# ScalarE copies the up tile, GpSimd multiplies: the hidden product of a fused AdaLN and FFN kernel

## The chip, the cores and the metric

The kernel runs on one core of a Trainium2 chip. Its engines are TensorE (PE in the profile, its weight loads PEld), VectorE (DVE), ScalarE (ACT), GpSimd (POOL) and SyncE (SP, which here only issues DMAs). Each engine works through its own instruction stream in order and waits on semaphores for the others. The metric is the device time of one execution in microseconds (us); lower is better.

## What is computed

Two layers work on x, four batches of 512 tokens by 512 channels. The parts that the change touches belong to the first layer's FFN; the rest sets the work that runs beside it.

```python
def _L0_ffn_ref(x, gate_up_packed, gate_up_scales, down_packed, down_scales):
    ...
    gate_up = jnp.einsum('bsh,oh->bso', x, w_gu)
    gate, up = (gate_up[..., :I], gate_up[..., I:])     # I = 1408
    h = jax.nn.silu(gate) * up
    y = jnp.einsum('bsi,hi->bsh', h, w_down)
    rms = jnp.sqrt(jnp.mean(y * y, axis=-1, keepdims=True) + EPS)
    return y / rms
...
x = x + _L0_ffn_ref(_L0_cond_ref(x, ...), ...)
x = x + _L1_ffn_ref(_L1_cond_ref(x, ...), ...)
```

Each `_cond_ref` is a recurrence over the tokens, run forwards and backwards (numerator and denominator), with a quotient at the end. The second FFN normalises each row, picks one of 64 groups of eight channels for it and evaluates a spline there.

## The kernel before

Channels stand on the 128 partitions and the 512 tokens of a batch on the free axis. The FFN's 1408 inner channels are 11 tiles of 128 (`PAIRS`), so that a batch b has 11 iterations j. In iteration j TensorE makes a gate tile and an up tile, each of 12 matmuls (4 channel tiles times three products of high and low halves, L830 to L832), into the banks `ffn_bank(j, 0)` and `ffn_bank(j, 1)`. Three banks serve them in turn, so the gate tile of j+2 lands in the bank of the up tile of j, and the up tile of j+1 in the bank of the gate tile of j.

From there the hidden tile goes through five steps:

1. ScalarE: tanh of the gate tile into `Tg[j % 2]` (`gate_tanh`, L765; signal `silu_tanh_ready`).
2. VectorE: (tanh + 1) * gate, in place in `Tg` (L1258; `silu_ready`). TensorE's next up tile waits for this.
3. VectorE: times the up tile, read from its bank (L1262; `hidden_ready`). TensorE's gate tile of j+2 waits for this.
4. ScalarE: the fp16 high half `h_hi` (L783; `hidden_high`).
5. GpSimd: the low half `h_lo` = `Tg` - `h_hi` (L530; `hidden_low`).

After the 11 iterations TensorE multiplies the halves by the down weights (L931 to L933) for four row tiles c, and the row stage (norms, mixing with the second recurrence's quotient, and later the choice of a group) follows.

The recurrences are worked in between, step k at a time (32 steps). By the tables `SCAN_AT`, `WEIGH_AT` and `DIVIDE_AT` an even iteration from j = 2 on carries on VectorE the cap of the next side tile (L1014, into `E`), the own weight (L1044), the denominator's sum and floor (L1052, L1060) and the two factors of the quotient (L1068, L1080); an odd one carries four scans (L1028, L1035). On ScalarE an even iteration carries two squares for the quotient (L611) ahead of `h_hi`, and behind it an exponential and a scaled copy (L580, L584), the reciprocal's seed (L600, which waits for the floor) and then the tanh of j+1. An odd one carries, behind `h_hi`, the own exponential and its scaling (`own_exp`, L593, L595) and the tanh of j+1. On GpSimd an even iteration carries behind `h_lo` the product `ekv` (L417) and the three of `seeded` (L424, L426, L428), an odd one nothing more.

Three things come on top. In batch 0 the weights are still being unpacked: one or two tiles per iteration, by ScalarE (`sign_carry`, L575), VectorE (`products`, L1004, L1007) and GpSimd (`low_product`, L462). In the batches after it, j = 3 has GpSimd's `select_slice` (L513) ahead of `h_lo`, and j = 4 has VectorE's `gather` (L1207). And in batch 3 no recurrence step is left from j = 9 on, with only the last quotient in j = 8. An iteration with none of it has its tanh of j+1 ahead of `h_hi` (`early`).

Of the kernel before, what the change touches and what calls it, by code (L numbers as in the profile page):

```python
# [7 lines left out]
B, T, C = 4, 512, 512  # L8
P = 128
# [45 lines left out]
def build_program(nc, xT, kT, x, cond, w0, w1, u0, u1, gu_pack, gu_scale, dn_pack, dn_scale,  # L55
# [29 lines left out]
    with ctx:  # L85
# [3 lines left out]
        def sem(name):  # L89
# [22 lines left out]
        G = sb("G", [P, 2, 2, T], f32)  # L112
        Tg = sb("Tg", [P, 2, T], f32)
        gam = sb("gam", [P, C], f32)
        bet = sb("bet", [P, C], f32)
# [86 lines left out]
                 "numerator_seeded factor_squared first_factor_applied quotient_ready gate_tanh_ready "  # L202
                 "input_ready input_high input_low gate_ready up_ready silu_tanh_ready silu_ready hidden_ready "
                 "hidden_high hidden_low quotient_turned quotient_rows y_ready y_squares_summed "
# [182 lines left out]
        def _(g):  # L387
# [135 lines left out]
            def iteration(b, last):  # L523
                mix(b, -1)
                for j in range(PAIRS):
                    e = PAIRS * b + j
                    if b > 0 and j == SELECT_AT:
                        select_slice(b - 1)
                    g.wait_ge(s["hidden_high"], e + 1)
                    g.tensor_tensor(h_lo[:, j, :], Tg[:, j % 2, :], h_hi[:, j, :], ALU.subtract).then_inc(s["hidden_low"], 1)  # L530
                    if b > 0 and j == 0:
                        rows(TC * b, first=False)
                    if b == 0:
                        for i in unpack_with(j):
                            low_product(i)
                    mix(b, j)
                for c in range(TC):
                    rows(TC * b + c, second=c > 0, cap=mixing(b, PAIRS + c)[3], weigh=mixing(b, PAIRS + c)[1])
# [18 lines left out]
        def _(a):  # L557
# [199 lines left out]
            def gate_tanh(b, j):  # L757
# [7 lines left out]
                a.activation(Tg[:, j % 2, :], ffn_bank(j, 0), ACT.Tanh, scale=2.0).then_inc(s["silu_tanh_ready"], 1)  # L765

            for b in range(B):
                mix(b, -1)
# [3 lines left out]
                for j in range(PAIRS):  # L772
# [5 lines left out]
                    if mixing(b, j)[2] is not None:  # L778
                        squares(mixing(b, j)[2])
                    if early:  # L780
                        gate_tanh(b, j + 1)
# [36 lines left out]
        def _(pe):  # L818
# [63 lines left out]
            for b in range(B):  # L882
                for j in range(PAIRS):
# [4 lines left out]
                    if j == 0 and b > 0:  # L888

                        pe.wait_ge(s["hidden_ready"], e)  # L890
                        pe.wait_ge(s["quotient_rows"], TC * b)
# [6 lines left out]
                    else:  # L898
                        for part in range(2):
                            if j == 1 and part == 0 and b > 0:  # L900
                                continue
                            if part == 1 and j >= 1:
                                pe.wait_ge(s["silu_ready"], e)
                            elif part == 0 and j >= 2:
                                pe.wait_ge(s["hidden_ready"], e - 1)
                            for m in range(CT):
                                if b == j == part == 0:
                                    pe.wait_ge(s["input_low"], m + 1)
                                last = product(j, part, m)
                            last.then_inc(s[("gate_ready", "up_ready")[part]], 1)  # L910
# [52 lines left out]
        def _(v):  # L963
# [288 lines left out]
            for b in range(B):  # L1252
                mix_first(b, -1)
                mix(b, -1)
                for j in range(PAIRS):
# [3 lines left out]
                    mix_first(b, j)  # L1259
                    v.wait_ge(s["silu_ready"], e + 1)  # L1260
                    v.wait_ge(s["up_ready"], e + 1)
                    nc.vector.tensor_tensor(Tg[:, j % 2, :], Tg[:, j % 2, :], ffn_bank(j, 1), ALU.mult).then_inc(s["hidden_ready"], 1)  # L1262
                    if b > 0 and j < 2:
# [152 lines left out]
```

## Time and profile before

| | us |
|---|---|
| median of 3 runs | 617.49 |
| lowest and highest | 617.37, 617.85 |
| time of the profiled execution | 618.38 |
| span of its trace | 616.6 |
| VectorE busy | 502.0 (81%) |
| TensorE busy | 412.8 (67%) |
| GpSimd busy | 360.6 (58%) |
| ScalarE busy | 326.7 (53%) |

The profiled execution's time is 0.89 us over the median, and 1.8 us over the span of its instructions. The busy shares are averages over the whole program; which engine holds the others up in a given stage is read from the timeline of that stage, where each row has the start, the duration, the line and, in brackets, how long the engine sat idle ahead of it and what released it.

### The profile page before, as it was taken

Reading aid. Unit: us, or ns where it says so; the run is one execution under the profiler, and the core shown is the slowest. Engines: PE = TensorE matmul, PEld = TensorE weight load, DVE = VectorE, ACT = ScalarE, POOL = GpSimd, SP = SyncE. Lnnn points to the kernel's source line nnn. Section 1 sums busy time; section 2 is a strip of 40 time slices with the busy share of each in tenths; the row PEclk is TensorE's granted clock in tenths of the full one; section 3 lists DMA queues with packets and bytes.
Section 4 is the critical chain, followed back from the end, with each engine's and each line's share of the span. In section 5 each row is a group of like instructions: output and inputs, shape, how many; then the busy total and the mean of one; then the engine's idle time right before and its main releaser. Section 6 shows DMA issues by size and latency. Waiting matters only on the chain.

```text
span 616.6 us, 6131 instructions
## 1 busy us (share of the span) xinstructions
PE 412.8 (67%) x1878; PEld 184.2 (30%) x1878; DVE 502.0 (81%) x712; ACT 326.7 (53%) x628; POOL 360.6 (58%) x299
## 2 busy tenths in 40 slices
PE   0000156767779768879959696998868879994800
PEld 0000022323234324333424242444323324542500
DVE  3999858999998787999986699998877995267587
ACT  2654525455457856346487663556866443356405
POOL 2474777777776636847485477546746744235046
PEclk9999997898889879989999798999997979997555
DMA  7400020000061020000000200100000001200004
GB/s 259 177 18 17 1 86 4 14 18 17 18 210 47 1 86 17 19 17 28 25 18 2 83 24 12 35 17 19 18 18 17 1 0 39 102 36 0 1 1 104
DMA packets 14513, 25.06 MB, mean 41 GB/s; under 512 B 3152, under 2 KB 3344, under 8 KB 14480
## 3 DMA queue, kind: packets, MB, share of 16 engines
q1 hardware_dynamic: 13040, 24.62, 11.4%
q0 software_dynamic: 1440, 0.04, 0.7%
q8 instruction: 15, 0.25, 0.2%
q14 instruction: 18, 0.15, 0.1%
HBM read 20.42 MB, written 4.24 MB: 40 GB/s over the span
## 4 chain that ended last, share of the span: by engine, by line
DVE 49%; issue 19%; ACT 11%; PE 10%; POOL 5%; POOLq 0%; DVEq 0%; ACTq 0%
DVE F L1028 10%; DVE G L1035 7%; DVE F L1044 3%; DVE ps L1052 3%; DVE G L1060 2%; DVE Tg L1262 2%; DVE Tg L1258 2%; DVE xs L1207 2%; PE ps L830 2%; DVE ps L1080 2%; PE ps L878 2%; PE ps L831 2%; DVE E L1014 2%; ACT Tg L765 2%; PE ps L832 2%
## 5 line engine op out<-in xcount | busy, mean ns | idle before, releaser
L830 PE MATMUL ps<-base_hi,wg_hi 128*128 128x512 f16 x352 | 144.0, 409 | 92.7 <-DVE Tg L1258 56.5
L831 PE MATMUL ps<-base_lo,wg_hi 128*128 128x512 f16 x352 | 143.2, 407 | 0.0
L832 PE MATMUL ps<-base_hi,wg_lo 128*128 128x512 f16 x352 | 142.5, 405 | 0.0
L530 POOL TENSOR_TENSOR h_lo<-Tg,h_hi 128x512 f16<-128x512 f32 x44 | 52.1, 1183 | 115.1 <-ACT h_hi L783 114.8
L783 ACT ACTIVATE h_hi<-Tg 128x512 f16<-128x512 f32 x44 | 27.7, 630 | 128.8 <-DVE Tg L1262 128.8
L931 PE MATMUL ps<-wd_hi,h_hi 128*128 128x512 f16 x176 | 69.6, 395 | 19.3 <-DVE xf L1182 14.8
L830 PEld LDWEIGHTS ps<-base_hi,wg_hi 128*128 128x128 f16 x352 | 36.1, 103 | 150.9 <-DVE Tg L1258 69.0
L1035 DVE TENSOR_TENSOR_SCAN G<-ps,F 128x512 f32<-128x512 f32 x64 | 78.9, 1274 | 1.1
L932 PE MATMUL ps<-wd_lo,h_hi 128*128 128x512 bf16 x176 | 69.5, 395 | 0.0
L933 PE MATMUL ps<-wd_hi,h_lo 128*128 128x512 f16 x176 | 69.0, 392 | 0.0
L417 POOL TENSOR_TENSOR ekv<-E,vs 128x512 f32<-128x512 f32 x32 | 40.6, 1270 | 43.3 <-ACT E L580 24.8
L1258 DVE SCALAR_TENSOR_TENSOR Tg<-Tg,ps 128x512 f32<-128x512 f32 x44 | 29.6, 673 | 28.2 <-ACT Tg L765 28.2
L832 PEld LDWEIGHTS ps<-base_hi,wg_lo 128*128 128x128 bf16 x352 | 36.6, 104 | 48.1 <-issue 11.7
L426 POOL TENSOR_TENSOR EU<-G,F 128x512 f32<-128x512 f32 x32 | 43.4, 1355 | 10.9 <-ACT F L600 10.9
L831 PEld LDWEIGHTS ps<-base_lo,wg_hi 128*128 128x128 f16 x352 | 36.3, 103 | 41.0 <-issue 8.8
L1028 DVE TENSOR_TENSOR_SCAN F<-ps,ekv 128x512 f32<-128x512 f32 x32 | 38.4, 1199 | 9.7 <-POOL ekv L417 9.7
L424 POOL TENSOR_TENSOR G<-G,F 128x512 f32<-128x512 f32 x32 | 40.8, 1274 | 4.7 <-DVE F L1044 4.7
L428 POOL TENSOR_TENSOR G<-G,F 128x512 f32<-128x512 f32 x32 | 43.0, 1342 | 0.0
L600 ACT ACTIVATE F<-G 128x512 int32<-128x512 int32 x32 | 20.1, 628 | 41.7 <-DVE G L1060 41.7
L1028 DVE TENSOR_TENSOR_SCAN F<-ps,E 128x512 f32<-128x512 f32 x32 | 38.9, 1216 | 3.6 <-ACT E L580 3.5
L1262 DVE TENSOR_TENSOR Tg<-Tg,ps 128x512 f32<-128x512 f32 x44 | 29.9, 681 | 4.7 <-PE ps L832 4.0
L765 ACT ACTIVATE Tg<-ps 128x512 f32<-128x512 f32 x44 | 25.8, 585 | 10.7 <-PE ps L832 10.7
(169 smaller groups left out, 868.4 us busy)
## 6 DMA issues: line engine op xcount, KB each, us to landing
kbuf<-in_kT SPq DMA_DIRECT2D x32, 256.0 KB, 3.1
xTb<-in_xT SPq DMA_DIRECT2D x4, 1024.0 KB, 5.1
z<-in_x SPq DMA_DIRECT2D x4, 1024.0 KB, 9.5
out<-z SPq DMA_DIRECT2D x16, 256.0 KB, 2.7
h_lo<-in_gu_pack SPq DMA_DIRECT2D x1, 704.0 KB, 6.5
xf<-in_gu_scale SPq DMA_DIRECT2D x1, 704.0 KB, 7.8
z<-in_dn_pack SPq DMA_DIRECT2D x1, 640.0 KB, 11.3
h_hi<-in_dn_scale SPq DMA_DIRECT2D x1, 640.0 KB, 11.9
```

What stands on the lines that cost most here:

```text
L426: g.tensor_tensor(EU[:, i, :], G[:, i, 0, :], F[:, i, 0, :], ALU.mult).then_inc(s["denominator_seeded"], 1)
L428: g.tensor_tensor(G[:, i, 1, :], G[:, i, 1, :], F[:, i, 0, :], ALU.mult).then_inc(s["numerator_seeded"], 1)
L530: g.tensor_tensor(h_lo[:, j, :], Tg[:, j % 2, :], h_hi[:, j, :], ALU.subtract).then_inc(s["hidden_low"], 1)
L830: nc.tensor.matmul(dst, wg_hi[:, m, cols], base_hi[:, m, :], start=(m == 0), stop=False)
L831: nc.tensor.matmul(dst, wg_hi[:, m, cols], base_lo[:, m, :], start=False, stop=False)
L832: return nc.tensor.matmul(dst, wg_lo[:, m, cols], base_hi[:, m, :], start=False, stop=(m == CT - 1))
L931: nc.tensor.matmul(dst, h_hi[:, j, rows], wd_hi[:, j, :], start=(j == 0), stop=False)
L932: nc.tensor.matmul(dst, h_hi[:, j, rows], wd_lo[:, j, :], start=False, stop=False)
L933: last = nc.tensor.matmul(dst, h_lo[:, j, rows], wd_hi[:, j, :], start=False, stop=(j == PAIRS - 1))
L1028: nc.vector.tensor_tensor_scan(F[:, i, dst, :], d.broadcast_to([P, T]), src[:, :], 0.0, ALU.mult, ALU.add).then_inc(s["forward_scanned"], 1)
L1035: nc.vector.tensor_tensor_scan(rev(G[:, i, dst, :]), d.broadcast_to([P, T]), rev(F[:, i, dst, :]), edge_ps[:, dst:dst + 1], ALU.mult, ALU. ...
L1262: nc.vector.tensor_tensor(Tg[:, j % 2, :], Tg[:, j % 2, :], ffn_bank(j, 1), ALU.mult).then_inc(s["hidden_ready"], 1)
```

## The change

VectorE's product (L1262) goes. ScalarE copies the up tile out of its bank into a new SBUF tile `up` (one buffer, no second one), and GpSimd multiplies `Tg` by it in place. The copy stands in ScalarE's stream ahead of `h_hi`, behind the squares of an even iteration and ahead of an early tanh. The product stands in GpSimd's stream directly ahead of `h_lo`, and in j = 3 behind `select_slice`. TensorE's gate tile of j+2 now waits for the copy in place of the product. All else is as it was.

```diff
+        up = sb("up", [P, T], f32)
...
                     if b > 0 and j == SELECT_AT:
                         select_slice(b - 1)
+                    g.wait_ge(s["silu_ready"], e + 1)
+                    g.wait_ge(s["up_copied"], e + 1)
+                    g.tensor_tensor(Tg[:, j % 2, :], Tg[:, j % 2, :], up[:, :], ALU.mult).then_inc(s["hidden_ready"], 1)
                     g.wait_ge(s["hidden_high"], e + 1)
                     g.tensor_tensor(h_lo[:, j, :], Tg[:, j % 2, :], h_hi[:, j, :], ALU.subtract).then_inc(s["hidden_low"], 1)
...
+            def copy_up(b, j):
+
+                e = PAIRS * b + j
+                a.wait_ge(s["up_ready"], e + 1)
+                a.wait_ge(s["hidden_ready"], e)
+                a.activation(up[:, :], ffn_bank(j, 1), ACT.Copy).then_inc(s["up_copied"], 1)
+
...
                     if mixing(b, j)[2] is not None:
                         squares(mixing(b, j)[2])
+                    copy_up(b, j)
                     if early:
                         gate_tanh(b, j + 1)
                     a.wait_ge(s["hidden_ready"], e + 1)
...
-                        pe.wait_ge(s["hidden_ready"], e)
+                        pe.wait_ge(s["up_copied"], e)
...
                             elif part == 0 and j >= 2:
-                                pe.wait_ge(s["hidden_ready"], e - 1)
+                                pe.wait_ge(s["up_copied"], e - 1)
...
                     mix_first(b, j)
-                    v.wait_ge(s["silu_ready"], e + 1)
-                    v.wait_ge(s["up_ready"], e + 1)
-                    nc.vector.tensor_tensor(Tg[:, j % 2, :], Tg[:, j % 2, :], ffn_bank(j, 1), ALU.mult).then_inc(s["hidden_ready"], 1)
```

GpSimd's stream around j = 5 to 8 of a middle batch, before: the two `h_lo` of an odd and an even iteration stand next to each other, with the even one's four recurrence products behind them.

```order
L530 TENSOR_TENSOR h_lo<-Tg,h_hi 128x512 [waits hidden_high] x2
L417 TENSOR_TENSOR ekv<-E,vs 128x512 [waits forward_scanned,value_scaled,exp_ready]
L424 TENSOR_TENSOR G<-G,F 128x512 [waits backward_scanned,own_value_ready]
L426 TENSOR_TENSOR EU<-G,F 128x512 [waits seed_ready]
L428 TENSOR_TENSOR G<-G,F 128x512 [waits numerator_summed]
L530 TENSOR_TENSOR h_lo<-Tg,h_hi 128x512 [waits hidden_high] x2
```

The same place of the changed kernel, from the product of an even iteration to the two of the next odd one (lines below the new ones count higher).

```order
L532 TENSOR_TENSOR Tg<-Tg,up 128x512 [waits up_copied,silu_ready]
L534 TENSOR_TENSOR h_lo<-Tg,h_hi 128x512 [waits hidden_high]
L418 TENSOR_TENSOR ekv<-E,vs 128x512 [waits forward_scanned,value_scaled,exp_ready]
L425 TENSOR_TENSOR G<-G,F 128x512 [waits backward_scanned,own_value_ready]
L427 TENSOR_TENSOR EU<-G,F 128x512 [waits seed_ready]
L429 TENSOR_TENSOR G<-G,F 128x512 [waits numerator_summed]
L532 TENSOR_TENSOR Tg<-Tg,up 128x512 [waits up_copied,silu_ready]
L534 TENSOR_TENSOR h_lo<-Tg,h_hi 128x512 [waits hidden_high]
```

The product stands behind four recurrence products in an odd iteration, and each `h_lo` follows its own product with ScalarE's `h_hi` between the two.

ScalarE's stream of the same iterations before, from one even iteration's squares to the next odd one's tanh (L765 is the tanh, L783 `h_hi`).

```order
L611 ACTIVATE ps<-EU 128x512 [waits quotient_ready,numerator_seeded]
L611 ACTIVATE F<-EU 128x512
L783 ACTIVATE h_hi<-Tg 128x512 [waits hidden_ready]
L580 ACTIVATE E<-E 128x512 [waits side_capped]
L584 ACTIVATE vs<-kbuf,sc 128x512 [waits exp_value_ready,own_value_ready]
L600 ACTIVATE F<-G 128x512 [waits denominator_floored]
L765 ACTIVATE Tg<-ps 128x512 [waits hidden_low,gate_ready]
L783 ACTIVATE h_hi<-Tg 128x512 [waits hidden_ready]
L593 ACTIVATE ps<-kbuf,ul 128x512 [waits denominator_floored]
L595 ACTIVATE ps<-ps,kappa 128x512 [waits own_exp_ready]
L765 ACTIVATE Tg<-ps 128x512 [waits hidden_low,gate_ready]
```

And after.

```order
L615 ACTIVATE ps<-EU 128x512 [waits quotient_ready,numerator_seeded]
L615 ACTIVATE F<-EU 128x512
L776 ACTIVATE up<-ps 128x512 [waits hidden_ready,up_ready]
L795 ACTIVATE h_hi<-Tg 128x512 [waits hidden_ready]
L584 ACTIVATE E<-E 128x512 [waits side_capped]
L588 ACTIVATE vs<-kbuf,sc 128x512 [waits exp_value_ready,own_value_ready]
L604 ACTIVATE F<-G 128x512 [waits denominator_floored]
L769 ACTIVATE Tg<-ps 128x512 [waits hidden_low,gate_ready]
L776 ACTIVATE up<-ps 128x512 [waits hidden_ready,up_ready]
L795 ACTIVATE h_hi<-Tg 128x512 [waits hidden_ready]
L597 ACTIVATE ps<-kbuf,ul 128x512 [waits denominator_floored]
L599 ACTIVATE ps<-ps,kappa 128x512 [waits own_exp_ready]
```

The copy (L776) stands behind the squares and ahead of `h_hi`, and `h_hi`'s wait is now for GpSimd.

## Rows read from the trace of the kernel before

**Rows 1.** The page, part 1: busy time, share and instructions of each engine.

```profile
PE 412.8 (67%) x1878; PEld 184.2 (30%) x1878; DVE 502.0 (81%) x712; ACT 326.7 (53%) x628; POOL 360.6 (58%) x299
```

**Rows 2.** The page, part 4: the chain that ended last, by engine.

```profile
DVE 49%; issue 19%; ACT 11%; PE 10%; POOL 5%; POOLq 0%; DVEq 0%; ACTq 0%
```

**Rows 3.** The page, part 5: count, busy us, mean ns, idle before, releaser.

```profile
L530 POOL TENSOR_TENSOR h_lo<-Tg,h_hi 128x512 f16<-128x512 f32 x44 | 52.1, 1183 | 115.1 <-ACT h_hi L783 114.8
...
L1262 DVE TENSOR_TENSOR Tg<-Tg,ps 128x512 f32<-128x512 f32 x44 | 29.9, 681 | 4.7 <-PE ps L832 4.0
```

**Rows 4.** Timeline, VectorE, batch 2, j = 6 to 8: start, duration, what.

```profile
389.12 0.66 DVE L1258 SCALAR_TENSOR_TENSOR Tg<-Tg,ps 128x512 f32<-128x512 f32 x1
...
394.47 0.69 DVE L1258 SCALAR_TENSOR_TENSOR Tg<-Tg,ps 128x512 f32<-128x512 f32 x1 [0.59 <-ACT Tg L765]
...
395.80 1.22 DVE L1028 TENSOR_TENSOR_SCAN F<-ps,E 128x512 f32<-128x512 f32 x1
...
400.80 0.66 DVE L1258 SCALAR_TENSOR_TENSOR Tg<-Tg,ps 128x512 f32<-128x512 f32 x1
```

**Rows 5.** Timeline, ScalarE, the same iterations.

```profile
386.05 0.59 ACT L765 ACTIVATE Tg<-ps 128x512 f32<-128x512 f32 x1
...
387.05 0.63 ACT L611 ACTIVATE F<-EU 128x512 f32<-128x512 f32 x1
391.40 0.63 ACT L783 ACTIVATE h_hi<-Tg 128x512 f16<-128x512 f32 x1 [3.73 <-DVE Tg L1262]
...
396.45 0.67 ACT L593 ACTIVATE ps<-kbuf,ul 128x512 f32<-128x512 f32 x1
...
397.74 0.59 ACT L765 ACTIVATE Tg<-ps 128x512 f32<-128x512 f32 x1
```

**Rows 6.** Timeline, GpSimd, the same iterations.

```profile
392.11 1.16 POOL L530 TENSOR_TENSOR h_lo<-Tg,h_hi 128x512 f16<-128x512 f32 x1 [6.02 <-ACT h_hi L783]
393.30 1.27 POOL L417 TENSOR_TENSOR ekv<-E,vs 128x512 f32<-128x512 f32 x1
...
398.21 1.16 POOL L530 TENSOR_TENSOR h_lo<-Tg,h_hi 128x512 f16<-128x512 f32 x1
```

**Rows 7.** Timeline, GpSimd, batch 2, j = 0 to 3.

```profile
354.94 1.72 POOL L426 TENSOR_TENSOR EU<-G,F 128x512 f32<-128x512 f32 x1
...
357.86 1.16 POOL L530 TENSOR_TENSOR h_lo<-Tg,h_hi 128x512 f16<-128x512 f32 x1
...
369.55 3.69 POOL L513 TENSOR_TENSOR xf<-xf,onehot 128x2048 f32<-128x2048 f32 x1
```

**Rows 8.** Timeline, ScalarE, batch 2: the tanh of j = 2 and of 4, the seed of 4.

```profile
357.40 0.59 ACT L765 ACTIVATE Tg<-ps 128x512 f32<-128x512 f32 x1
...
369.09 0.59 ACT L765 ACTIVATE Tg<-ps 128x512 f32<-128x512 f32 x1
...
381.63 0.63 ACT L600 ACTIVATE F<-G 128x512 int32<-128x512 int32 x1 [3.94 <-DVE G L1060]
```

**Rows 9.** Timeline, VectorE, batch 2: the silu of j = 4 and of j = 10.

```profile
373.07 0.66 DVE L1258 SCALAR_TENSOR_TENSOR Tg<-Tg,ps 128x512 f32<-128x512 f32 x1
...
413.00 0.66 DVE L1258 SCALAR_TENSOR_TENSOR Tg<-Tg,ps 128x512 f32<-128x512 f32 x1
```

**Rows 10.** Timeline, ScalarE, batch 0: two sign carries, the tanh of j = 4, of 6.

```profile
104.02 1.99 ACT L575 ACTIVATE wg_lo<-wg_lo 128x1024 uint16<-128x1024 uint16 x2
...
124.53 0.59 ACT L765 ACTIVATE Tg<-ps 128x512 f32<-128x512 f32 x1
...
140.30 0.59 ACT L765 ACTIVATE Tg<-ps 128x512 f32<-128x512 f32 x1
```

**Rows 11.** Timeline, GpSimd, batch 0: `h_lo` of j = 1, a low product.

```profile
107.10 1.33 POOL L530 TENSOR_TENSOR h_lo<-Tg,h_hi 128x512 f16<-128x512 f32 x1
...
142.70 2.12 POOL L462 TENSOR_TENSOR wd_lo<-wd_lo,z 128x1024 bf16<-128x1024 f16 x1
```

**Rows 12.** Busy us by stretch, batch 3: PE, PEld, DVE, ACT, POOL, granted clock.

```profile
509.00:514.00 5.00, 5.00 (x25) 2.25 (x23) 4.12 (x7) 1.75 (x3) 4.02 (x4) 1.00 0.01 2
```

More of the change, by code:

```diff
@@ L202, in build_program @@
                  "numerator_seeded factor_squared first_factor_applied quotient_ready gate_tanh_ready "
-                 "input_ready input_high input_low gate_ready up_ready silu_tanh_ready silu_ready hidden_ready "
+                 "input_ready input_high input_low gate_ready up_ready up_copied silu_tanh_ready silu_ready hidden_ready "
                  "hidden_high hidden_low quotient_turned quotient_rows y_ready y_squares_summed "
```

## The prediction

> **What bounds the kernel now.** I began with the busy shares [rows 1]: VectorE at 81%, the others at 53 to 67%. The chain that ended last [rows 2] says the same, with 49% of the span on VectorE and 19% without a named cause, most of it the overlap of two scans. So VectorE is the first suspect, and a change that takes work off it could pay. The next view is the timeline of one pair of iterations in the middle of a batch, an even j and the odd one behind it, since their recurrence work differs. From the silu of j = 6 to that of j = 8 VectorE takes 400.80 - 389.12 = 11.68 us, and in that time it waits once, 0.59 us for the tanh of j = 7 [rows 4]. It is the bound there. ScalarE waits 3.73 us for the product in the even iteration [rows 5], and GpSimd 6.02 us for `h_hi` [rows 6], 115.1 us in all over 44 iterations [rows 3]. That looks like room, but the reader should see where in the stream it lies: all of it stands ahead of an even `h_lo`. The odd `h_lo` starts without a wait, straight behind the four recurrence products [rows 6].
>
> **What goes.** 44 products of 681 ns leave VectorE [rows 3]. Chained instructions overlap a little, so one gives back about 0.60 us to its successor; silu and product of j = 7 together took 395.80 - 394.47 = 1.33 us [rows 4], of which 0.6 to 0.7 goes. If VectorE stayed the bound, that would be 26 us. It does not stay the bound, as the next part shows.
>
> **What comes.** On ScalarE 44 copies out of a bank: no such copy is in the trace of before, but the tanh reads the same 128x512 from the same bank at 0.59 us [rows 5], which I take. On GpSimd 44 products of two SBUF tiles in f32: the same form is `ekv` at 1.27 us [rows 6], 54 to 56 us in all against 115.1 us of idle time. GpSimd's work alone would fit. The order of its stream doesn't let it.
>
> **The ring in a pair of iterations.** I count from the start of an even tanh, with each step from [rows 5, 6].
> - Behind the tanh the two squares: the tanh starts at 386.05, the second square at 387.05, and 0.52 later comes the copy, at 1.52.
> - From the start of an operation of 0.6 us on ScalarE to the start of what waits for it on GpSimd is 392.11 - 391.40 = 0.71. The even product starts at 2.23. The silu, started at 0.6 and done at 1.3, is not what it waits for; the copy behind the squares is.
> - 1.27 and a hand-off of 0.03: `h_hi` at 3.53. Another 0.71: `h_lo` at 4.24. Then 393.30 - 392.11 = 1.19: `ekv` at 5.43.
> - `ekv` and the three of `seeded` take 398.21 - 393.30 = 4.91. The odd product stands behind them and starts at 10.34, though its silu was done by 7.
> - 1.30 more: the odd `h_hi` at 11.64. ScalarE waits for it, with `own_exp` and the next tanh queued behind it; 0.54 to `own_exp`, then 397.74 - 396.45 = 1.29 to the tanh: 13.47.
>
> So a pair takes 13.47 us, where tanh to tanh took 397.74 - 386.05 = 11.69 [rows 5]. VectorE's own work would be 11.68 less two products, 10.4. The bound moves from VectorE to the ring GpSimd-ScalarE, and a pair gets 1.8 us longer. Nothing else in it is late: the silu of the odd iteration starts near 6.3, its scans end near 12, and the silu of the next even one waits for the tanh until 14.1. The copy's own wait for the last product costs nothing, since ScalarE waited for that product already ahead of `h_hi`. TensorE's gate tile now waits for the copy, which ends before the product did; its four groups of 12 matmuls take some 10.4 us at full clock, under 13.47, and they have 2 to 5 us of room ahead of each tanh, so that a lower clock after its longer idle time is covered.
>
> **A batch of the middle (1 and 2), summed.**
> - j = 0 and 1: before, GpSimd reached the odd `h_lo` at 357.86 without having waited for `h_hi` [rows 7]. Now the product stands there. It starts 0.3 earlier, since the even product ends that much before VectorE's did, at 357.56; `h_hi` at 358.86, then 0.54, a sign tile of 0.54 and 1.29 make the tanh of j = 2 start at 361.23, against 357.40 [rows 8]: +3.8.
> - j = 2 and 3: the ring's 13.47, a sign copy of 0.5 ahead of the product, and `select_slice` of 3.69 [rows 7], which stood under cover ahead of an `h_lo` nobody waited for and now stands ahead of a product: 17.6, against 369.09 - 357.40 = 11.69 [rows 8]: +5.9.
> - j = 4 and 5: the long `gather` holds the floor back, so the seed and not the product is late. The seed started 381.63 - 373.07 = 8.56 behind the silu [rows 8, 9], now 7.96, so 8.56 behind the tanh. Then 0.71, two products of 1.23, 1.30, 0.54, 1.29: 14.9, against 386.05 - 369.09 = 16.96 [rows 5, 8]: -2.1. Here the change wins.
> - j = 6 and 7: +1.8. j = 8 and 9: 13.47 against 413.00 - 400.80 = 12.2 [rows 4, 9]: +1.3.
>
> That is +10.7 at the tanh of j = 10. Before, the silu started 389.12 - 386.05 = 3.07 behind its tanh [rows 4, 5], because VectorE was busy; now it starts 0.6 behind it, so 2.5 of it is absorbed. In j = 10 VectorE saves one more product before the row stage, which VectorE bounds: 10.7 - 2.5 - 0.6 = 7.6 a batch, 15.2 for the two.
>
> **Batch 3.** The same +3.8 + 5.9 - 2.1 - 2.5 = +5.1 at the silu of j = 6. From there TensorE is busy without a gap at full clock [rows 12], no recurrence step stands behind `h_lo`, and tanh goes ahead of `h_hi`; I take nothing more there. The up tile of j = 6 waits for the silu of j = 5, by the same sum some 0.3 later: +5.4. The last `h_lo` comes 1.2 us later behind the last up tile, under the 30 matmuls that go ahead of those that need it.
>
> **Batch 0.** The ring holds in addition a low product of 2.1 [rows 11] and a sign carry, half of 1.99 [rows 10]: 13.47 + 2.1 + 0.95 = 16.5, with 0.4 for slower products beside the unpacking, 16.9. A pair took 140.30 - 124.53 = 15.77 [rows 10]: +1.1, for three pairs 3.4. In j = 1 a sign carry stands behind `h_hi` and VectorE needs it for its second unpacking there; `h_hi` now follows the product that starts where `h_lo` did, at 107.10 [rows 11], and the silu of j = 2 comes 3.7 late. Less 0.6 in j = 10: +6.5.
>
> **Sum.** 6.5 + 15.2 + 5.4 = +27.1. On the profiled execution's 618.38 that is 645.5, on the median 617.49 it is 644.6. I take **645 us**.
>
> **Bounds of the new product.** From 1.23 (start to start in the four of [rows 6]) to the 1.72 of an `EU` [rows 7]. It ran beside a VectorE addition with both inputs in SBUF. I take 1.27, since the products stand beside the own weight or the sums, which read a bank, and beside scans, next to which `ekv` ran at 1.27. The Trainium skill's page "SBUF — State Buffer", section "Who interferes with whom", says that a VectorE instruction with two SBUF inputs and a GpSimd instruction that reads SBUF exclude each other for a whole instruction. By that rule the sum stays as it is in batches 1 to 3, and only products beside batch 0's unpacking are blocked. At 1.72 for all of the some 40 products on the ring the sum would grow by 0.45 x 40 = 18, to 663. The other steps are known to 0.1 or so each: with 16 pairs and 0.5 us a pair, 8 us either way.
>
> **The rivals.**
> - *VectorE stays the bound.* If GpSimd gets through its stream under VectorE's work, 40 iterations give back 0.6 us: 593 us. For it speak 81% against 58% [rows 1] and 115 us of idle time [rows 3]; against it the place of that time, ahead of the even `h_lo` alone [rows 6]. It decides at a ring of 10.4 us a pair; I count 13.47, and it would need three operations fewer on GpSimd. 5%. The Trainium skill's page "Perfetto Trace Analysis", section "Optimizing Scalar/DVE Operations", advises just this, offloading a saturated VectorE to ScalarE or even GpSimd, with a warning that the shared port may undo it; by the advice alone the time would be the 593 of this rival.
> - *The products are blocked.* 1.72 each: 658 to 665 us. 8%.
> - *It comes out even.* GpSimd's idle time hides the product in all but j = 1 and 3: +3.8 + 3.7 per batch less what VectorE saves there, 615 to 622 us. It wants the even product to wait for the silu alone and the odd one not to stand behind `seeded`; the order of the streams speaks against both. 5%.
> - *My forecast*, 634 to 658 us: 78%. Some 4% is left for what I don't see.
>
> **Numbers.** The range that holds 8 in 10 is 634 to 659. A difference under 0.2%, 1.2 us, can't be told from no change here. Faster by more than that: the first rival and part of the third, 7%. Within it: 2%. Slower: 91%.
>
> **What would show it.** In the trace of after the pair from j = 6 to j = 8 of batch 2 is 13.5 us from tanh to tanh; the odd product on GpSimd starts straight behind `seeded`; ScalarE's wait ahead of `h_hi` is for GpSimd, and longest in odd iterations; VectorE waits for a tanh in even iterations too, and its busy share falls to some 73%; the even product waits for the copy, not the silu; `select_slice` is followed by a product at once. The batches grow by some 6.5, 7.6, 7.6 and 5.4 us. It is wrong if even pairs stay under 12 us, or if the product takes much over 1.3 us.

## The result and the profile after

| | before | after |
|---|---|---|
| median, us | 617.6 (4 runs) | 644.82 (4 runs, 644.5 to 644.94) |
| span of the profiled execution | 616.6 | 643.1 |
| mean granted TensorE clock | 0.900 | 0.884 |

The change makes the kernel slower: ratio 1.0436, 95% interval 1.0423 to 1.0448. The forecast of 645.0 was within 0.2 us of the time. Part of that is luck, since two of its terms missed in opposite directions (below).

The page of after, parts 1, 4 and 5, against [rows 1 to 3]:

```profile
PE 422.7 (66%) x1866; PEld 187.5 (29%) x1878; DVE 479.8 (75%) x668; ACT 345.8 (54%) x672; POOL 416.3 (65%) x343
...
DVE 24%; POOL 24%; ACT 21%; issue 16%; PE 8%; POOLq 0%; ACTq 0%; DVEq 0%
...
L795 ACT ACTIVATE h_hi<-Tg 128x512 f16<-128x512 f32 x44 | 27.7, 630 | 151.2 <-POOL Tg L532 151.2
L532 POOL TENSOR_TENSOR Tg<-Tg,up 128x512 f32<-128x512 f32 x44 | 57.0, 1295 | 60.2 <-ACT up L776 37.9
...
L1270 DVE SCALAR_TENSOR_TENSOR Tg<-Tg,ps 128x512 f32<-128x512 f32 x44 | 30.1, 685 | 69.9 <-ACT Tg L769 69.8
```

No engine got full. VectorE fell from 81% to 75%, GpSimd rose from 58% to 65%, and VectorE's part of the chain that ended last fell from 49% to 24%, with GpSimd and ScalarE at 24% and 21%. That is the picture of a ring: the end is set by hand-overs between three engines that all have idle time. The waits say where. ScalarE's `h_hi` waits 151.2 us for GpSimd's product, GpSimd's product waits 60.2 us, 37.9 of them for the copy, and VectorE's silu waits 69.8 us for a tanh. Waits of this kind were there before, but smaller: 128.8 us of `h_hi` for VectorE's product, and 28.2 us of the silu for the tanh, as the page of before has it:

```profile
L1258 DVE SCALAR_TENSOR_TENSOR Tg<-Tg,ps 128x512 f32<-128x512 f32 x44 | 29.6, 673 | 28.2 <-ACT Tg L765 28.2
```

One pair of iterations shows the ring, from the tanh of j = 6 to that of j = 8 in batch 2. The timeline of ScalarE in after, against [rows 5]:

```profile
408.90 0.59 ACT L769 ACTIVATE Tg<-ps 128x512 f32<-128x512 f32 x1
...
410.42 0.59 ACT L776 ACTIVATE up<-ps 128x512 f32<-128x512 f32 x1
412.46 0.63 ACT L795 ACTIVATE h_hi<-Tg 128x512 f16<-128x512 f32 x1 [1.44 <-POOL Tg L532]
...
420.55 0.63 ACT L795 ACTIVATE h_hi<-Tg 128x512 f16<-128x512 f32 x1 [4.85 <-POOL Tg L532]
...
422.38 0.59 ACT L769 ACTIVATE Tg<-ps 128x512 f32<-128x512 f32 x1
```

GpSimd in the same stretch, against [rows 6]:

```profile
411.16 1.27 POOL L532 TENSOR_TENSOR Tg<-Tg,up 128x512 f32<-128x512 f32 x1 [2.22 <-ACT up L776]
413.16 1.16 POOL L534 TENSOR_TENSOR h_lo<-Tg,h_hi 128x512 f16<-128x512 f32 x1 [0.74 <-ACT h_hi L795]
414.35 1.27 POOL L418 TENSOR_TENSOR ekv<-E,vs 128x512 f32<-128x512 f32 x1
...
418.03 1.26 POOL L429 TENSOR_TENSOR G<-G,F 128x512 f32<-128x512 f32 x1
419.26 1.26 POOL L532 TENSOR_TENSOR Tg<-Tg,up 128x512 f32<-128x512 f32 x1
```

And VectorE, against [rows 4]:

```profile
415.25 0.69 DVE L1270 SCALAR_TENSOR_TENSOR Tg<-Tg,ps 128x512 f32<-128x512 f32 x1 [1.53 <-ACT Tg L769]
...
423.00 0.69 DVE L1270 SCALAR_TENSOR_TENSOR Tg<-Tg,ps 128x512 f32<-128x512 f32 x1 [2.05 <-ACT Tg L769]
```

The pair takes 422.38 - 408.90 = 13.48 us, where it took 11.69. Read it as a circle. The copy starts 1.52 behind the tanh, behind the squares; the even product 0.74 behind the copy; the odd product only when the last product of `seeded` is through, at 419.26, though the odd silu had started at 415.25 and was done by 416. ScalarE sits 4.85 us ahead of the odd `h_hi`, and the next tanh stands behind that `h_hi`. VectorE, once the bound, waits for a tanh in both iterations, 1.53 us for that of j = 7 and 2.05 for that of j = 8.

The growth by batch, from the shift of the first silu of each: 8.2 in batch 0, 7.4 in batch 1, 7.45 in batch 2, and 3.4 from there to the end of the span.

### The profile page after: what moved, and what is told of

The parts are those of the page before. It is cut to its first block, busy times and chain, and to the rows that moved or that the text cites. A ratio compares the mean times of both kernels' runs of the same rounds, so it can differ in the third digit from the quotient of the medians.

```text
span 643.1 us, 6207 instructions
## 1 busy us (share of the span) xinstructions
PE 422.7 (66%) x1866; PEld 187.5 (29%) x1878; DVE 479.8 (75%) x668; ACT 345.8 (54%) x672; POOL 416.3 (65%) x343
## 4 chain that ended last, share of the span: by engine, by line
DVE 24%; POOL 24%; ACT 21%; issue 16%; PE 8%; POOLq 0%; ACTq 0%; DVEq 0%
POOL Tg L532 7%; POOL ekv L418 4%; POOL G L429 4%; POOL G L425 3%; DVE G L1047 3%; DVE F L1040 3%; ACT vs L588 2%; DVE xs L1219 2%; ACT E L584 2%; ACT h_hi L795 2%; POOL xf L514 2%; ACT ps L597 2%; PE ps L890 2%; ACT Tg L769 2%; ACT ps L615 1%
## 5 line engine op out<-in xcount | busy, mean ns | idle before, releaser
L842 PE MATMUL ps<-base_hi,wg_hi 128*128 128x512 f16 x352 | 147.7, 420 | 100.5 <-DVE Tg L1270 64.5
L843 PE MATMUL ps<-base_lo,wg_hi 128*128 128x512 f16 x352 | 146.3, 416 | 0.0
L844 PE MATMUL ps<-base_hi,wg_lo 128*128 128x512 f16 x352 | 146.0, 415 | 0.0
L795 ACT ACTIVATE h_hi<-Tg 128x512 f16<-128x512 f32 x44 | 27.7, 630 | 151.2 <-POOL Tg L532 151.2
L532 POOL TENSOR_TENSOR Tg<-Tg,up 128x512 f32<-128x512 f32 x44 | 57.0, 1295 | 60.2 <-ACT up L776 37.9
L1270 DVE SCALAR_TENSOR_TENSOR Tg<-Tg,ps 128x512 f32<-128x512 f32 x44 | 30.1, 685 | 69.9 <-ACT Tg L769 69.8
L944 PE MATMUL ps<-wd_lo,h_hi 128*128 128x512 bf16 x164 | 65.1, 397 | 0.0
L425 POOL TENSOR_TENSOR G<-G,F 128x512 f32<-128x512 f32 x32 | 41.5, 1298 | 4.7 <-DVE F L1056 4.7
L429 POOL TENSOR_TENSOR G<-G,F 128x512 f32<-128x512 f32 x32 | 40.9, 1278 | 0.0
L556 POOL DMA_INDIRECT out<-xs,slice_at x10 | 16.7, 1665 | 25.1 <-DVE xs L1360 23.3
```

Of the source, the lines that this page charges most:

```text
L425: g.tensor_tensor(G[:, i, 1, :], G[:, i, 1, :], F[:, i, 1, :], ALU.add).then_inc(s["numerator_summed"], 1)
L429: g.tensor_tensor(G[:, i, 1, :], G[:, i, 1, :], F[:, i, 0, :], ALU.mult).then_inc(s["numerator_seeded"], 1)
L532: g.tensor_tensor(Tg[:, j % 2, :], Tg[:, j % 2, :], up[:, :], ALU.mult).then_inc(s["hidden_ready"], 1)
L842: nc.tensor.matmul(dst, wg_hi[:, m, cols], base_hi[:, m, :], start=(m == 0), stop=False)
L843: nc.tensor.matmul(dst, wg_hi[:, m, cols], base_lo[:, m, :], start=False, stop=False)
L844: return nc.tensor.matmul(dst, wg_lo[:, m, cols], base_hi[:, m, :], start=False, stop=(m == CT - 1))
```

## The experiments

All are compared with the kernel before (617.5 to 618.0 us beside them). My theory: the loss is a matter of place. The chain tanh, silu, copy, product, high half, low half crosses engines several times for every j, and the copy and above all the odd product stand behind other work in their streams. The main rival: it is a matter of work, GpSimd's product at 1.27 us being nearly twice VectorE's at 0.68 wherever it stands.

| kernel | us | ratio, 95% interval |
|---|---|---|
| after | 644.82 | 1.0436 (1.0423 to 1.0448) |
| select_late | 642.63 | 1.0397 (1.038 to 1.0414) |
| odd_gpsimd | 640.8 | 1.0378 (1.036 to 1.0396) |
| copy_first | 635.78 | 1.0291 (1.0273 to 1.0308) |
| copy_only | 628.18 | 1.017 (1.0153 to 1.0187) |
| copy_bank | 620.87 | 1.0049 (1.0032 to 1.0066) |
| odd_gpsimd_ahead | 615.38 | 0.9968 (0.9958 to 0.9979) |
| odd_ahead_only | 612.21 | 0.9909 (0.9893 to 0.9926) |
| even_gpsimd | 611.98 | 0.991 (0.9893 to 0.9926) |
| even_copy_first | 610.99 | 0.9901 (0.9885 to 0.9918) |
| odd_ahead | 609.06 | 0.9856 (0.9839 to 0.9872) |

### Half of the products: which iterations pay

`even_gpsimd` has copy and GpSimd product in even iterations only, `odd_gpsimd` in odd ones only (`BY_POOL` is 1, 3, 5, 7, 9 there); the others keep VectorE's product from the bank.

```diff
+BY_POOL = (0, 2, 4, 6, 8, 10)
...
+                    if j in BY_POOL:
                         g.wait_ge(s["silu_ready"], e + 1)
...
+                    if j not in BY_POOL:
+                        v.wait_ge(s["silu_ready"], e + 1)
+                        v.wait_ge(s["up_ready"], e + 1)
+                        nc.vector.tensor_tensor(Tg[:, j % 2, :], Tg[:, j % 2, :], ffn_bank(j, 1), ALU.mult).then_inc(s["hidden_ready"], 1)
```

Expected of even_gpsimd:

> Copy and GpSimd's product in even iterations only; in odd ones VectorE multiplies from the bank as before. The order theory: the even product lies in GpSimd's idle time ahead of h_lo, and no product stands behind the four recurrence products. GpSimd's and ScalarE's ring is then 9.6 us a pair and VectorE bounds again, at 11.68 - 0.6 = 11.1 us a pair. 24 products off VectorE, less those of the end: 607 us (603 to 612), faster than both kernels. The work theory (each product moved to GpSimd costs its share) expects half of the loss and more: 631 us.

Expected of odd_gpsimd:

> The counterpart: copy and GpSimd's product in odd iterations only. The order theory: VectorE's even product is ready 2.85 us behind the tanh instead of 3.50, the rest of the ring stays, the pair from the tanh of j = 6 to that of j = 8 takes 12.8 us instead of 13.5, and the time is 636 us (632 to 640): 20 products cost two thirds of the loss, where the other 24 gain. The work theory expects some 629 us, a little under half of the loss.

Measured: 611.98 and 640.8. The same change is a gain of about 5.5 us in the even iterations and a loss of over 23 us in the odd ones. The two don't add up to the loss of both, 27 us: a VectorE relieved of the even product gains time only while VectorE is the bound, and on the ring the same change costs (12.87 us a pair without it, 13.48 with it). In `even_gpsimd` the pair takes 11.30 us where I expected 11.1. The timeline of its VectorE at j = 7 shows where:

```profile
389.88 0.69 DVE L1302 SCALAR_TENSOR_TENSOR Tg<-Tg,ps 128x512 f32<-128x512 f32 x1 [0.79 <-ACT Tg L797]
```

Without the even product VectorE gets through sooner, but waits 0.79 us for the odd tanh, 0.20 more than before [rows 4]. Over 16 pairs that is some 3 of the 5 us over my 607; the rest I have not followed. In `odd_gpsimd` the pair from j = 6 on takes 12.87, as expected, from the product behind `seeded`, but the time lies over the 632 to 640 that I gave. The pair of j = 4 and 5 is one reason: it takes 14.92 us, 0.61 more than in after. VectorE's even product stands ahead of the long `gather` again there, and the seed comes 8.00 us behind its silu instead of 7.41.

### The copy ahead of the squares

```diff
+                    copy_up(b, j)
                     if mixing(b, j)[2] is not None:
                         squares(mixing(b, j)[2])
-                    copy_up(b, j)
```

> The changed kernel with the copy ahead of the two squares instead of behind them; nothing added or taken away. The order theory: the even product starts 1.33 us behind the tanh, when the silu is done, instead of 2.23, and a pair from the tanh of j = 6 takes 12.6 us instead of 13.48; 0.9 us in three pairs of batches 0, 1 and 2 and in one of batch 3 make 636 us (633 to 639). A theory of work or of blocked products expects no change, 644.8 us.

Measured: 635.78, with the pair at 12.74. So 9.0 of the 27 us go back to ScalarE's copy standing behind two squares that nobody waits for so early. The rest is elsewhere.

### The selection behind the product of j = 3

```diff
-                    if b > 0 and j == SELECT_AT:
-                        select_slice(b - 1)
                     g.wait_ge(s["silu_ready"], e + 1)
...
+                    if b > 0 and j == SELECT_AT:
+                        select_slice(b - 1)
```

> The changed kernel with GpSimd's selection of the slice (3.69 us, once a batch in batches 1 to 3) put behind the product and the low part of j=3 instead of ahead of them. My theory: in the changed kernel the selection stands on the ring (silu of j=3 at 368.86 us, product of j=3 not before 373.36), so the pair from tanh of j=2 to tanh of j=4 should shrink from 17.59 us to about 14.0; the next pair grows by some 1.4 us, since the selection now runs ahead of GpSimd's seed of j=4. Net about -2.3 us a batch in three batches: 638 us (636 to 641). Rival (only the number of operations on GpSimd counts, not their place): 644 to 646, no change.

Measured: 642.63, 2 us instead of 7. The first half is as expected: the pair from j = 2 to j = 4 takes 389.77 - 375.80 = 13.97. But the next one grew by 2.33 and not by 1.4. The timeline of its VectorE at j = 4 tells why:

```profile
390.40 0.69 DVE L1270 SCALAR_TENSOR_TENSOR Tg<-Tg,ps 128x512 f32<-128x512 f32 x1 [1.15 <-ACT Tg L769]
391.00 2.73 DVE L1026 TENSOR_SCALAR E<-kbuf 128x512 f32<-128x512 f32 x1
```

Its GpSimd at the same time:

```profile
389.77 3.68 POOL L514 TENSOR_TENSOR xf<-xf,onehot 128x2048 f32<-128x2048 f32 x1
393.41 1.45 POOL L530 TENSOR_TENSOR Tg<-Tg,up 128x512 f32<-128x512 f32 x1
```

The cap, a scalar operation on f32 in SBUF that mostly takes 0.42 us, takes 2.73 here and ends when the selection ends; the floor and so the seed come 2.3 us later behind their silu. That leaves 1.3 us a batch, 3.8 in all by the up tile of j = 6 in batch 3 (526.44 against 530.21). Of these 1.9 go again behind that tile, on TensorE; the windows there are shown further down.

### The odd product ahead of `seeded`

This is the test of the theory: all operations of the changed kernel, each on its engine, in another order. `odd_ahead_only` moves GpSimd's odd product; `odd_ahead` also has the copy ahead of the squares.

```diff
             def mix(b, i):
...
+                if weigh is not None and 0 <= i < PAIRS - 1 and i % 2 == 0:
+                    product_up(b, i + 1)
                 if weigh is not None:
                     seeded(weigh)
...
-                    g.wait_ge(s["silu_ready"], e + 1)
-                    g.wait_ge(s["up_copied"], e + 1)
-                    g.tensor_tensor(Tg[:, j % 2, :], Tg[:, j % 2, :], up[:, :], ALU.mult).then_inc(s["hidden_ready"], 1)
+                    if not (j % 2 == 1 and mixing(b, j - 1)[1] is not None):
+                        product_up(b, j)
```

`product_up` holds the two waits and the product. At j = 3 the product also gets ahead of `select_slice` by this.

Expected of odd_ahead:

> The changed kernel with ScalarE's copy ahead of its squares, and with GpSimd's product of each odd iteration put ahead of the even iteration's seeded numerator instead of behind it. The same operations on the same engines, in another order. My theory (the loss is the chain tanh, silu, copy, product, high part, low part that runs through four engines once per j, with GpSimd's seeded sum standing between low part and next product): the pair is then bound by GpSimd's own 9.85 us of work and its waits, about 11.0 us against 13.48, that is near 605 us (598 to 614), below both kernels. Rival (the added work of GpSimd is itself too much, wherever it stands): 635 us or more, as copy_first alone.

Expected of odd_ahead_only:

> The changed kernel with only the odd product put ahead of the seeded numerator on GpSimd; ScalarE's copy stays behind its squares. Theory: the odd copy and product come sooner, but the even product still waits for the copy behind the squares (0.74 us a pair in the changed kernel's trace): about 612 to 622 us, between odd_ahead and the changed kernel. Rival (work counts, not place): 644 us.

Measured: 609.06 and 612.21, both below the kernel before. GpSimd of `odd_ahead` from j = 5 to j = 7 of batch 2:

```profile
377.48 1.26 POOL L530 TENSOR_TENSOR Tg<-Tg,up 128x512 f32<-128x512 f32 x1 [2.85 <-DVE Tg L1277]
...
382.37 1.17 POOL L541 TENSOR_TENSOR h_lo<-Tg,h_hi 128x512 f16<-128x512 f32 x1
383.48 1.47 POOL L530 TENSOR_TENSOR Tg<-Tg,up 128x512 f32<-128x512 f32 x1
385.69 1.16 POOL L541 TENSOR_TENSOR h_lo<-Tg,h_hi 128x512 f16<-128x512 f32 x1 [0.74 <-ACT h_hi L802]
...
388.55 1.27 POOL L530 TENSOR_TENSOR Tg<-Tg,up 128x512 f32<-128x512 f32 x1 [0.40 <-DVE Tg L1277]
```

From odd product to odd product it takes 388.55 - 377.48 = 11.07 us, of which GpSimd waits 0.74 + 0.40. The odd product now waits for its silu, and `seeded` stands behind it, with the odd `h_lo`, for which nobody hurries, behind that. GpSimd is busy for 417.2 us, 69% of the span, against 416.3 in after: the work fits, and 35.8 us lie between two orders of it. The rival is out. So is the one that the products are blocked: they take 1357 ns in the mean here, more than the 1295 of after. `odd_ahead_only` keeps the even product behind the copy and pays 0.55 us a pair for it (its pair takes 394.30 - 382.68 = 11.62).

### The copy by itself, and the product's second operand

Two kernels keep the product on VectorE. In `copy_only` it reads the SBUF copy; in `copy_bank` it reads the bank as before, but waits for the copy, which nobody reads.

```diff
+                    v.wait_ge(s["silu_ready"], e + 1)
+                    v.wait_ge(s["up_copied"], e + 1)
+                    nc.vector.tensor_tensor(Tg[:, j % 2, :], Tg[:, j % 2, :], up[:, :], ALU.mult).then_inc(s["hidden_ready"], 1)
```

That is `copy_only`; `copy_bank` has `ffn_bank(j, 1)` in place of `up[:, :]`, and TensorE's next tiles wait for `hidden_ready` as before. GpSimd's product is gone in both.

Expected of copy_only:

> ScalarE copies the up tile as in the changed kernel, but VectorE makes the product, from the copy in SBUF. The order theory (the loss is the place of GpSimd's product in its stream) expects nearly the time of the kernel before, 616 to 624 us: the copy of an even iteration ends at 2.1 us behind its tanh, ahead of VectorE's product there, and in an odd one at 1.1, behind a silu that ends at 1.3. The work theory (44 copies of 0.59 us on ScalarE are a good part of the loss) expects 630 us or more. If VectorE's product, now with two inputs in SBUF, is held up by GpSimd's instructions in odd iterations, that adds up to 1.2 us in some 20 of them and is seen in the product's duration, over 0.68 us.

Expected of copy_bank:

> ScalarE's copy as in copy_only, but VectorE's product reads the up tile from its bank as before; it waits for the copy (two engines may not read the bank at once) and nobody reads the copy. Against copy_only (628.2 us) only the product's second operand differs. Theory A (the 10.7 us of copy_only come from the product with both operands in SBUF, which the trace shows at 829 ns in the mean against 681, and from what it then meets on GpSimd): 617 to 621 us. Theory B (they come from ScalarE's time for the copy and from VectorE's wait for it): 626 to 630 us.

Measured: 628.18 and 620.87. The first was a miss: a change that I took for nearly free cost 10.7 us. The second splits it, each against the kernel before beside it: 2.8 us with the copy and VectorE's wait for it, and some 8 more (7.3 between the two times themselves) with both operands read from SBUF. One thing more differs between the two: TensorE's gate tile is released by the copy in `copy_only` and by the later product in `copy_bank`. The groups of instructions by line and shape have, in `copy_only`:

```profile
L427 POOL TENSOR_TENSOR EU<-G,F 128x512 f32<-128x512 f32 x32 | 47.1, 1471 | 10.8 <-ACT F L601 10.8
...
L1271 DVE TENSOR_TENSOR Tg<-Tg,up 128x512 f32<-128x512 f32 x44 | 36.5, 829 | 7.8 <-ACT up L773 7.3
```

and in `copy_bank`:

```profile
L427 POOL TENSOR_TENSOR EU<-G,F 128x512 f32<-128x512 f32 x32 | 42.0, 1312 | 10.9 <-ACT F L601 10.9
...
L1271 DVE TENSOR_TENSOR Tg<-Tg,ps 128x512 f32<-128x512 f32 x44 | 30.0, 681 | 7.5 <-ACT up L773 7.0
```

The product takes 829 ns against 681, which is 6.5 us over 44 products, and GpSimd's products beside it grow too. One meeting of the two, in `copy_only` in batch 2 at j = 7, in the timeline of VectorE:

```profile
403.95 1.17 DVE L1271 TENSOR_TENSOR Tg<-Tg,up 128x512 f32<-128x512 f32 x1
```

And in that of GpSimd:

```profile
403.29 1.28 POOL L425 TENSOR_TENSOR G<-G,F 128x512 f32<-128x512 f32 x1
404.52 1.73 POOL L427 TENSOR_TENSOR EU<-G,F 128x512 f32<-128x512 f32 x1
```

They take turns. GpSimd's `G` ends at 404.57; VectorE's product, issued at 403.95, ends 0.55 later at 405.12; `EU`, issued at 404.52, ends 1.13 behind that. That is how it looks if neither runs while the other does, each row containing its wait. The Trainium skill's page "SBUF — State Buffer", section "Who interferes with whom", says this of a VectorE instruction with two SBUF inputs beside a GpSimd one that reads SBUF; the trace agrees, with 1.17 for 0.68 and 1.73 for 1.27.

The 2.8 us of `copy_bank` are not spread over 44 copies either. Its batch 0 loses nothing (the first silu of batch 1 is at 227.17 against 227.12), batches 1 and 2 lose 1.2 us each, all of it by the silu of j = 2. At j = 1 of batch 2 the product waits 0.35 us for the copy, and the next operation of VectorE, a product with both inputs in SBUF, slides into one of GpSimd's. VectorE of before:

```profile
354.67 0.87 DVE L1167 TENSOR_TENSOR xf<-xf,bet 128x512 f32<-128x512 f32 x1
```

And of `copy_bank`:

```profile
356.24 1.77 DVE L1176 TENSOR_TENSOR xf<-xf,bet 128x512 f32<-128x512 f32 x1
```

### Two combinations

`even_copy_first` is `even_gpsimd` with the copy ahead of the squares; `odd_gpsimd_ahead` is `odd_gpsimd` with the odd product ahead of `seeded` and the copy ahead of the squares. Their diffs are those above.

Expected of even_copy_first:

> even_gpsimd (612.0 us: copy and GpSimd product for even j only, VectorE's product from the bank for odd j) with the copy ahead of ScalarE's squares. Theory: there too the even product waits for the copy and not for silu, so the pair gives back up to the 0.74 us that it gave in copy_first, and less where VectorE sets the pace: 605 us (601 to 610). Rival (VectorE alone is the bound of even_gpsimd): 611 to 613, no change.

Expected of odd_gpsimd_ahead:

> odd_gpsimd (640.8 us: copy and GpSimd product for odd j only) with that product ahead of the seeded numerator on GpSimd, and the copy ahead of the squares. Same operations, another place. Theory (the place in GpSimd's order made odd_gpsimd slow, not which products went there): 608 us (602 to 614), about as odd_ahead. Rival (an odd product is dear on GpSimd wherever it stands): over 625.

Measured: 610.99, where I expected 605; the time of `even_gpsimd` lies 1 us above, inside the intervals. The rival was right. GpSimd of `even_copy_first` in batch 2, j = 6:

```profile
385.38 1.39 POOL L560 TENSOR_TENSOR Tg<-Tg,up 128x512 f32<-128x512 f32 x1 [3.77 <-DVE Tg L1302]
```

It starts 3.80 behind the tanh (381.58) and waits for the silu; the copy, started 1.76 behind the tanh (383.34, after a wait for TensorE's up tile), was through before the silu began. In `even_gpsimd` too the even product waits for the silu, 52.9 of its 54.9 us, and not for the copy as I had assumed. With VectorE as the bound the silu is what is late, so the copy's place is free; in `copy_first` VectorE was not the bound, and it was worth 9 us.

`odd_gpsimd_ahead` came to 615.38, 25.4 us less than `odd_gpsimd`, but over the 602 to 614 that I gave. The place of the product is again most of it. In the pair from j = 6 on it takes 396.98 - 385.52 = 11.46 us against the 11.07 of `odd_ahead`, with this on VectorE:

```profile
387.81 0.92 DVE L1064 TENSOR_SCALAR E<-kbuf 128x512 f32<-128x512 f32 x1
...
389.31 0.67 DVE L1313 TENSOR_TENSOR Tg<-Tg,ps 128x512 f32<-128x512 f32 x1
...
393.08 0.69 DVE L1308 SCALAR_TENSOR_TENSOR Tg<-Tg,ps 128x512 f32<-128x512 f32 x1 [0.59 <-ACT Tg L803]
```

VectorE has the even product to do and waits only 0.59 in the pair: it is the bound again, and the cap beside GpSimd's `h_lo` takes 0.92 for 0.42.

## Why the forecast was right, and where it was not

**The bound moves to a ring of 13.47 us.** Right: 13.48 in the trace, with each start within 0.04 of the sum. The even product waits for the copy and not for the silu, the odd one starts straight behind `seeded`. `odd_ahead`, `copy_first` and `odd_gpsimd` show both links by removing them.

**The product takes 1.27.** Right in the middle of the 44 (median 1267 ns), 1295 in the mean. The rival of 1.72 for all did not come about. The reason I gave, that the products stand beside operations that read a bank, holds for most; where one stands beside the cap (1.38) or a product of the unpacking with both inputs in SBUF (1.50) it takes longer.

**How far VectorE was the bound.** Two readings of the kernel before were too strong. Of the 115.9 us of the chain without a named cause only some 27 lie between two scans, a quarter and not most. And of GpSimd's 115.1 us of idle time ahead of `h_lo` 7.8 stand ahead of odd ones, at j = 7 and 9 of batch 3. Neither enters the sum.

**j = 0 and 1, +3.8.** The tanh of j = 2 is at 377.00, which less the batch's shift of 15.65 is 3.95 late. Right.

**j = 2 and 3, 17.6.** Right: 17.59. GpSimd of after there, the selection and the product that it holds up:

```profile
387.82 3.69 POOL L514 TENSOR_TENSOR xf<-xf,onehot 128x2048 f32<-128x2048 f32 x1
391.46 1.27 POOL L532 TENSOR_TENSOR Tg<-Tg,up 128x512 f32<-128x512 f32 x1
```

**j = 4 and 5, 14.9.** Mis-sized: 14.31. I took the way from silu to seed over from before, 8.56 with 0.6 off for the product. The cap in it took 0.99 us before, beside an `h_lo` of GpSimd's, and takes 0.42 now that nothing runs there. VectorE of before:

```profile
373.65 0.99 DVE L1014 TENSOR_SCALAR E<-kbuf 128x512 f32<-128x512 f32 x1
```

And of after:

```profile
395.21 0.69 DVE L1270 SCALAR_TENSOR_TENSOR Tg<-Tg,ps 128x512 f32<-128x512 f32 x1 [4.77 <-ACT Tg L769]
395.81 0.42 DVE L1026 TENSOR_SCALAR E<-kbuf 128x512 f32<-128x512 f32 x1
```

**7.6 for batches 1 and 2 each.** 7.4 and 7.45: right, with the 0.6 of j = 4 partly made up by a slack that absorbed 2.8 instead of 3.1.

**Batch 0, +6.5.** Too small: 8.2. The silu of j = 2 is 3.95 late (117.86 against 113.91) and not 3.7. From there to the silu of j = 10 (184.85 against 176.55) another 4.35 come, and not 3.4: 1.54 and 1.56 in the two pairs from j = 4 to 8, 0.66 and 0.59 in the pairs ahead of and behind them. And of the 0.6 that j = 10 was to give back, 0.09 came. These make 0.25 + 0.95 + 0.51 = 1.7. The term at fault in the two middle pairs is the 0.4 us "for slower products beside the unpacking": they took 17.30 us, not 16.9. GpSimd of after, from the tanh of j = 4 at 133.66 on:

```profile
135.91 1.50 POOL L532 TENSOR_TENSOR Tg<-Tg,up 128x512 f32<-128x512 f32 x1 [1.08 <-ACT up L776]
...
141.36 1.27 POOL L418 TENSOR_TENSOR ekv<-E,vs 128x512 f32<-128x512 f32 x1
...
144.00 1.72 POOL L427 TENSOR_TENSOR EU<-G,F 128x512 f32<-128x512 f32 x1
...
146.89 1.26 POOL L532 TENSOR_TENSOR Tg<-Tg,up 128x512 f32<-128x512 f32 x1
```

The product loses 0.23 and the four recurrence products 146.89 - 141.36 = 5.53 instead of 4.91, so 0.62, in all 0.85: 13.47 + 2.1 + 0.95 + 0.85 = 17.37. On the ring each tenth of that counts. Why j = 10 gave back so little I have not followed.

**Batch 3, +5.4.** Right up to the point that I named and wrong from there: 3.4. The up tile of j = 6 is 530.21 - 501.73 = 28.48 late, of which 23.1 came before the batch, so 5.4. "From there I take nothing more" is the step that failed. TensorE in before, the first and the fifteenth matmul from there on the timeline:

```profile
501.73 0.61 PE L830 MATMUL ps<-base_hi,wg_hi 128*128 128x512 f16 x1 [4.39 <-DVE Tg L1258]
...
507.57 0.38 PE L832 MATMUL ps<-base_hi,wg_lo 128*128 128x512 f16 x1
```

The windows around it in before (start:end, length, busy us of PE, PEld, DVE, ACT, POOL, granted clock, DMA share, GB/s):

```profile
499.00:504.00 5.00, 2.27 (x6) 0.89 (x7) 4.38 (x7) 2.65 (x5) 3.36 (x3) 0.66 0.00 0
504.00:509.00 5.00, 5.00 (x17) 1.89 (x15) 4.93 (x7) 1.88 (x4) 0.29 (x1) 0.66 0.00 0
```

The same tile in the timeline of after, and the first matmul of the up tile after it:

```profile
530.21 0.39 PE L842 MATMUL ps<-base_hi,wg_hi 128*128 128x512 f16 x1 [1.79 <-DVE Tg L1270]
...
535.97 0.39 PE L842 MATMUL ps<-base_hi,wg_hi 128*128 128x512 f16 x1 [0.41 <-DVE Tg L1270]
```

And a window of after:

```profile
529.00:534.00 5.00, 3.79 (x18) 1.78 (x19) 4.47 (x6) 2.13 (x4) 4.24 (x4) 1.00 0.00 0
```

Before, TensorE came to this run of matmuls out of 4.39 us of idleness. Its first 14 matmuls took 507.57 - 501.73 = 5.84 us, about 0.42 each, the lower of the clock's two levels (1.2 GHz); from there on they follow each other by 0.22, the upper one (2.4 GHz). The 0.66 of the windows is a mean over both. In after TensorE came out of 1.79 us, the clock was 1.00, and 14 matmuls take 3.02 us. So before loses 2.8 us there, and after 0.6 in its wait for the silu of j = 6. At the first transpose of the row stage the shift is 561.23 - 534.98 = 26.25 us, 2.2 less than at this tile, and at the end of the span 26.5. [rows 12] is the window behind these, where both kernels have the full clock; I had looked at the stretch where TensorE is the bound, and not at how it enters it. `select_late` shows the same in the other direction. There the tile starts 3.8 us earlier than in after, but out of a longer idle time. Its first matmul on the timeline:

```profile
526.44 0.61 PE L842 MATMUL ps<-base_hi,wg_hi 128*128 128x512 f16 x1 [5.53 <-DVE Tg L1270]
```

And its windows there:

```profile
524.00:529.00 5.00, 2.56 (x7) 0.91 (x8) 4.34 (x7) 1.61 (x4) 3.71 (x3) 0.63 0.00 0
529.00:534.00 5.00, 5.00 (x18) 1.99 (x17) 4.94 (x7) 3.90 (x7) 2.08 (x2) 0.69 0.00 0
```

Its span ends 1.9 us earlier than that of after instead of 3.8. The other runs agree. From the first matmul of this tile to the end of the span it takes 112.7 to 113.0 us in the four kernels that come to it out of 1.5 to 2.7 us of idleness (after, `copy_first`, `odd_gpsimd`, `copy_only`), and 113.4 to 114.9 in the eight that come out of 4.1 to 5.5; the mean granted clock of the next 3 us is 1.00 in the four and 0.50 to 0.59 in the eight. `odd_ahead`, with the same work on the same engines as after, takes 114.9 against 112.9. No run changes the clock alone.

**VectorE's busy share near 73%.** 75%. I took 44 x 0.68 off; the busy time fell by 22.2 us, 0.50 for each product. Neighbours overlap, and a removed product takes its overlap with it; that this is the whole difference I have not shown.

**The sum.** 27.1 forecast, 26.5 in the spans: 1.7 too little in batch 0 against 2.0 too much in batch 3 and 0.35 in batches 1 and 2. Right in the mechanism, in its place and in its main term; with only one of those two misses the forecast would have been 2 us off, still inside its range.

**The rivals.** "VectorE stays the bound" at 593 us fell for the reason given, the place of GpSimd's idle time. Its condition was a ring of 10.4 us, and even the best order that I found has 11.07. The Trainium skill's page "Perfetto Trace Analysis", section "Optimizing Scalar/DVE Operations", says that offloading work from a saturated VectorE to ScalarE or even GpSimd may make sense. The runs bear it out for one order of the streams (609.06) and not for another (644.82). "It comes out even" wanted the odd product not to stand behind `seeded`; with that, the kernel did not come out even but ahead.

## What to carry to other kernels

An engine's idle time is room only at the places where it lies. Before an operation is moved to an engine with idle time, walk one period of the loop over all engines and look at what stands ahead of it in the new stream and who waits behind it; here the same operations in two orders were 36 us apart. If the new step closes a ring, put it ahead of everything in its stream that nobody waits for yet, the helper copy too, provided the ring and not another engine is the bound. And when a long run of matmuls follows a stall, look at the granted clock with which the run begins: here it went with the length of that stall.

## What I had not expected of the hardware

- A VectorE scalar operation with one f32 input in SBUF (the cap, 128x512) takes 0.42 us by itself, 0.92 to 1.00 when it starts about half a microsecond into an `h_lo` of GpSimd's (1.16 us), and 2.73 beside the 3.69 us selection. The product of GpSimd that starts 0.16 us into a cap takes 1.38 (`even_gpsimd`: 1380 ns in the mean). The Trainium skill's page "SBUF — State Buffer", section "Who interferes with whom", counts the scalar operation among those that can, under conditions, take the port pair that VectorE shares with GpSimd. The trace agrees: the 2.73 us end 0.28 behind the selection.
- VectorE's product costs 681 ns with the second operand in a bank and 829 with it in SBUF, with the same code around it but for TensorE's release (`copy_bank`, `copy_only`). Copying the tile out to SBUF to relieve the bank made VectorE's own product dearer.
- GpSimd's product of two f32 tiles of 128x512 takes 1.27 us, and a step from ScalarE's start to GpSimd's 0.70 to 0.74. The ring of the changed kernel holds two such steps in a pair, 0.74 and 0.70 of its 13.5 us.
